# FFN weights quantised in natural layout on ScalarE and turned as signs on TensorE, in a GNN + linear attention + ternary FFN layer

## Chip, cores and metric

The kernel runs on one core of a Trainium2 chip. Times are device microseconds of that core. Engines are named as in the profile: PE is TensorE, ACT ScalarE, DVE VectorE, POOL GpSimd, SP the engine that issues the DMAs.

## Reference

```python
xn = layernorm(x)                                   # x: 1250 x 512
msg = segment_sum(xn[src], dst, 1250)               # 20000 edges
h = xn @ W_self + (msg / max(deg, 1)) @ W_neigh + b
h = where(h >= 0, h, 0.01 * h);  h = h / max(norm(h), 1e-12)
q, k, v = split(xn @ w_qkv)                         # 8 heads of 64
qf, kf = elu(q) + 1, elu(k) + 1
att = (qf @ (kf.T @ v)) / (qf @ sum(kf) + 1e-6)
x = x + h + att @ w_proj + b_proj
def quantised(w):                                   # groups of 128 along the input axis
    s = mean(abs(w), group) + 1e-5
    return clip(round(w / s), -1, 1) * s
y = layernorm(x)
x = x + (silu(y @ quantised(w_gate).T) * (y @ quantised(w_up).T)) @ quantised(w_down).T    # FFN width 1408
```

## The kernel before

Rows of x are worked on in ten tiles of 128 nodes (the last has 98). Five hand-written instruction streams, one an engine, run side by side and meet only at semaphores; each engine takes its instructions strictly in the order written. Stages, in time:

1. *K and V* (to about 85 us): layer norm, transposes, K and V projections. DVE and ACT also sum the absolute values of the FFN weights from their natural layout (`piece`, 33 units of 128x512); from the sums DVE makes the scales `sc` and their inverses `rinv`, both 128 x 132: one column for each unit and group of 128.
2. *Q and attention* (to about 140 us). At step `RINV_AT` PE transposes `rinv`, ACT copies it out, and SP writes it to `inverse_scale_rows` in HBM.
3. *Mix loop*: ten tiles of the output projection (`node_rows(i, PROJ_, ...)`, line 1469). Beside tiles 4, 7 and 9 stands one *count window* (`count_window`, line 1403): DVE builds one-hot rows of the edges (`lo_hot` line 1075, `key_hot` line 1079, both f16), PE multiplies them (line 1408) into a table of edge counts, and ACT copies the table out (`counts_out`, line 699). There are 40 windows. Heads of windows are built two windows ahead; further rounds go through two tail slots that PE frees.
4. *Neighbour loop* (lines 1474 to 1479): ten tiles of xn @ W_neigh, one window beside each of the first nine. ACT takes each tile out of PSUM (line 722), DVE the low part (line 1068).
5. *Message loop* (lines 1524 to 1537): for each tile s a window, the self rows (line 1488), a window, the messages (count table times neighbour rows, line 1495) in three parts with a window between the first two, and the transposes of the normed rows of tile s-2 (line 1299). On DVE tile s has three windows, `hidden_node` (ends with `kf`, line 1184) and `add_normed` (ends with the variance, line 1197). On ACT it has the norm (lines 755, 758), the standard deviation (line 763), the bias written into the PSUM bank of the next self rows (`biased_bank`, line 750), and the messages out of PSUM (line 743). PE's `self_rows(d)` waits for `bias_set` for tiles 2 to 7.
6. *FFN*: eleven blocks of 128 FFN columns, each over three chunks of nodes. It reads the ternary weights back from HBM, and its per-group scales come from `sc` as it takes the products out of PSUM.

The ternary weights are made beside stages 3 to 5, in 33 *units* (22 of gate and up, 11 of down). Before the change the host gives a second copy of the FFN weights, transposed (`ffn_T`, input axis on the partitions). For unit u, SP loads it into `raw_f` (line 462) and the inverse scales, repeated over all partitions, into `rinv_bc` (line 465); POOL multiplies the two (line 561); ACT adds 1.5 * 2^23, which rounds (line 703), and takes the sign of the rest (line 709) into `t_out`; SP writes it to HBM (line 470). Two buffers of each. ACT does six units in the mix loop, eleven in the neighbour loop and sixteen, two a tile, in tiles 0 to 7 of the message loop.

Of the kernel before, what the change touches and what calls it, by code (L numbers as in the profile page):

```python
# [79 lines left out]
def gnn_mix_ffn_kernel(nc, x, src, dst, W_self, W_neigh, b, w_qkv, w_proj, b_proj, w_gate, w_up, w_down, ffn_T, rinv_rows, t_gu, t_dn, outT):  # L80
    ctx = ExitStack()
    with ctx:
# [56 lines left out]
        t_out = at("t_out", [P, 2, KC, P], BF16, C1)  # L139
        rinvT = at("rinvT", [P, 2, P], F32, C1)  # L140
# [15 lines left out]
        round_c = at("round_c", [P, 2], F32, small + 1984)  # L156

# [64 lines left out]
        rinv_t, rinv_copied, rinv_out = sem("rinv_t"), sem("rinv_copied"), sem("rinv_out")  # L222
        rinv_in = [sem(f"rinv_in{n}") for n in range(2)]
        scaled_f = sem("scaled_f")
        f_in = [sem(f"f_in{n}") for n in range(2)]
        qr_ready, tq_ready = sem("qr_ready"), sem("tq_ready")
# [22 lines left out]
        RINV_BANK = 1  # L249
        RINV_AT = 5  # L250
# [158 lines left out]
        def _(sp):  # L409
# [42 lines left out]
            sp.wait_ge(rinv_copied, 2)  # L452
            sp.dma_start(rinv_rows[0:P, :], rinvT[:, 0, :]).then_inc(rinv_out, 16)
            sp.dma_start(rinv_rows[P:, :], rinvT[0:UNITS_W * KC - P, 1, :]).then_inc(rinv_out, 16)
            sp.wait_ge(rinv_out, 32)
# [16 lines left out]
            for u in range(2):  # L472
                load_raw(u)
            for u in range(UNITS_W):
                spill(u)
                if u + 2 < UNITS_W:
                    load_raw(u + 2)
# [27 lines left out]
        def _(pool):  # L505
# [10 lines left out]
            pool.memset(vx[:, :, :, P:P + 2], 1.0).then_inc(consts, 1)  # L516

# [37 lines left out]

            def scale_raw(u):
                if u >= UNITS_W:
                    return
                pool.wait_ge(f_in[u % 2], 16 * (u // 2 + 1))
                pool.wait_ge(rinv_in[u % 2], 16 * (u // 2 + 1))  # L560
                pool.tensor_tensor(raw_f[:, u % 2], raw_f[:, u % 2], rinv_bc[u % 2][:, :, :], ALU.mult).then_inc(scaled_f, 1)  # L561

            for u in range(UNITS_W):
                scale_raw(u)
# [35 lines left out]
        def _(act):  # L600
# [68 lines left out]
            for s in range(NT + YT_LAG):  # L669
# [625 lines left out]
        def _(pe):  # L1295
# [228 lines left out]
            for s in range(NT):  # L1524
# [10 lines left out]
                if s >= 2:  # L1535
                    normed_T(s - 2)
# [104 lines left out]
```

## Time and profile before

| | us |
|---|---|
| median of 3 runs | 516.08 |
| the three runs | 511.57, 517.14, 516.08 |
| profiled execution, its own time | 513.87 |
| its span in the profile | 511.9 |

The profile is one execution. A group of its rows shows a view: busy time is what an engine spent in instructions, the idle time before an instruction is put down to what released it, and matmuls are pipelined, so the start of the next one tells more than the duration of one.

### The profile page before, as it was taken

The numbers are of one execution on the slowest core, as the hardware profiler recorded it, in microseconds if no ns is written. First come the engines' busy times: TensorE is split into PE (matmuls) and PEld (weight loads), VectorE is DVE, ScalarE is ACT, GpSimd is POOL, SyncE is SP. The second block draws the span as 40 slices with busy tenths as digits, with TensorE's granted clock in tenths as the row PEclk, the third lists the DMA queues.
The fourth block names the chain that finished last, engine by engine and source line by source line (L and its number), as shares of the span: only waits on it lengthen the run. The fifth ranks groups of instructions, "written<-read, shape, count | busy, mean of one in ns | idle before, by whom it ended". The sixth has DMA issues, their size and how long they took to land.

```text
span 511.9 us, 9244 instructions
## 1 busy us (share of the span) xinstructions
PE 465.3 (91%) x2618; PEld 388.8 (76%) x2618; DVE 424.2 (83%) x967; ACT 282.8 (55%) x653; POOL 223.2 (44%) x205
## 2 busy tenths in 40 slices
PE   3999999998969788879988988999999999999994
PEld 2788787798827456648777767887899999999984
DVE  5858643666894699979888889879999999999996
ACT  5386466324103234554645545437777778877772
POOL 3229202600512213323123212101799999999994
PEclk9999999999987899998999998999999999999998
DMA  8956440200323414454343333111111100010005
GB/s 307 378 186 207 123 123 2 82 7 2 102 53 121 135 47 148 130 152 147 105 115 104 104 105 107 63 61 41 42 33 31 32 24 19 22 33 10 3 2 200
DMA packets 34704, 47.44 MB, mean 93 GB/s; under 512 B 2898, under 2 KB 18294, under 8 KB 34648
## 3 DMA queue, kind: packets, MB, share of 16 engines
q1 hardware_dynamic: 34376, 46.42, 28.5%
q8 instruction: 25, 0.41, 0.3%
q10 hardware_dynamic: 272, 0.36, 0.2%
q14 instruction: 31, 0.25, 0.2%
HBM read 39.81 MB, written 6.95 MB: 91 GB/s over the span
## 4 chain that ended last, share of the span: by engine, by line
PE 61%; DVE 21%; issue 8%; DVEq 4%; ACT 4%; DMA 1%; SPq 0%
PE ps L1309 22%; PE ps L1562 19%; PE ps L1578 10%; DVE key_hot L1079 6%; PE ps L1408 3%; PE ps L1495 3%; DVE lo_hot L1075 3%; PE ps L1325 1%; DVEq L1075 1%; PE ps L1299 1%; DMA raw_w<-in_L_mix_w_qkv 1%; DVEq L1079 1%; DVE stats L890 1%; PE ps L1396 1%; DVE x_sb L1194 1%
## 5 line engine op out<-in xcount | busy, mean ns | idle before, releaser
L561 POOL TENSOR_TENSOR raw_f<-raw_f,rinv_bc 128x512 f32<-128x512 f32 x33 | 44.5, 1351 | 146.3 <-DMA rinv_bc<-inverse_scale_rows 146.3
L1562 PE MATMUL ps<-xnT_h,t_w 128*128 128x384 f32 (+2 forms) x264 | 94.2, 357 | 1.2 <-DVE gate_s L1237 0.9
L1562 PE MATMUL ps<-xnT_l,t_w 128*128 128x384 f32 (+2 forms) x264 | 92.8, 352 | 0.0
L1309 PE MATMUL ps<-w_h,xnT_h 128*128 128x512 f32 (+1 forms) x160 | 69.1, 432 | 14.8 <-ACT ps L750 10.0
L1079 DVE TENSOR_SCALAR key_hot<-iota,edge 125x320 f16<-125x320 f16 x244 | 78.3, 361 | 0.1
L586 POOL TENSOR_TENSOR accT<-down_s,accT 128x512 f32<-128x512 f32 (+2 forms) x62 | 68.2, 1102 | 9.9 <-ACT down_s L810 8.9
L1075 DVE TENSOR_TENSOR lo_hot<-iota,edge 125x256 f16<-125x256 f16 x122 | 56.7, 465 | 11.8 <-issue 9.7
L1309 PE MATMUL ps<-w_l,xnT_h 128*128 128x512 f32 (+1 forms) x160 | 66.1, 413 | 0.0
L1309 PE MATMUL ps<-w_h,xnT_l 128*128 128x512 f32 (+1 forms) x160 | 65.3, 408 | 0.0
L1237 DVE SCALAR_TENSOR_TENSOR gate_s<-ps,sc,gate_s 128x512 f32<-128x512 f32 (+2 forms) x99 | 63.6, 643 | 1.1 <-ACT gate_s L810 0.5
L1237 DVE SCALAR_TENSOR_TENSOR up_s<-ps,sc,up_s 128x512 f32<-128x512 f32 (+2 forms) x99 | 63.5, 641 | 0.0
L1408 PE MATMUL ps<-key_hot,lo_hot 125*128 125x320 f16 x244 | 45.0, 308 | 12.3 <-DVE key_hot L1079 12.0
L1562 PEld LDWEIGHTS ps<-xnT_h,t_w 128*128 128x128 f32 x264 | 49.7, 188 | 7.1 <-DVE gate_s L1237 1.2
L1562 PEld LDWEIGHTS ps<-xnT_l,t_w 128*128 128x128 f32 x264 | 49.7, 188 | 3.6
L1495 PE MATMUL ps<-pn_h,cnt_h 128*128 128x258 f32 (+3 forms) x200 | 51.1, 293 | 0.0
L577 POOL TENSOR_TENSOR up_s<-gate_s,up_s 128x512 f32<-128x512 f32 (+2 forms) x33 | 36.2, 1096 | 33.2 <-DVE up_s L1237 33.0
L1309 PEld LDWEIGHTS ps<-w_h,xnT_h 128*128 128x128 f32 (+1 forms) x160 | 31.4, 196 | 24.8 <-ACT ps L750 11.2
L1578 PE MATMUL ps<-hT_h,t_d 128*128 128x512 f32 (+2 forms) x132 | 46.9, 355 | 3.0 <-issue 3.0
L810 ACT ACTIVATE down_s<-ps,sc 128x512 f32<-128x512 f32 (+2 forms) x62 | 37.8, 609 | 20.5 <-PE ps L1578 18.8
L1495 PE MATMUL ps<-pn_l,cnt_h 128*128 128x256 f32 (+1 forms) x200 | 48.9, 282 | 0.0
L1578 PE MATMUL ps<-hT_l,t_d 128*128 128x512 f32 (+2 forms) x132 | 46.4, 351 | 0.0
L1237 DVE SCALAR_TENSOR_TENSOR accT<-ps,sc,accT 128x384 f32<-128x384 f32 (+2 forms) x70 | 44.1, 639 | 1.6 <-PE ps L1578 1.6
(168 smaller groups left out, 1012.2 us busy)
## 6 DMA issues: line engine op xcount, KB each, us to landing
raw_f<-ffn_transposed SPq DMA_DIRECT2D x33, 256.0 KB, 3.0
rinv_bc<-inverse_scale_rows SPq DMA_DIRECT2D x33, 256.0 KB, 3.5
piece<-in_L_ffn_w_gate SPq DMA_DIRECT2D x11, 256.0 KB, 3.6
piece<-in_L_ffn_w_up SPq DMA_DIRECT2D x11, 256.0 KB, 3.2
piece<-in_L_ffn_w_down SPq DMA_DIRECT2D x11, 256.0 KB, 3.4
ternary_gate_up<-t_out SPq DMA_DIRECT2D x22, 128.0 KB, 1.7
tb_w<-ternary_gate_up SPq DMA_DIRECT2D x11, 256.0 KB, 2.9
raw_w<-in_L_mix_w_qkv SPq DMA_DIRECT2D x8, 256.0 KB, 5.6
```

Source lines behind the costliest of these rows:

```text
L561: pool.tensor_tensor(raw_f[:, u % 2], raw_f[:, u % 2], rinv_bc[u % 2][:, :, :], ALU.mult).then_inc(scaled_f, 1)
L577: pool.tensor_tensor(up_s[:, full_of(t) % 3, 0:w], gate_s[:, full_of(t) % 2, 0:w], up_s[:, full_of(t) % 3, 0:w], ALU.mult).then_inc(hid_re ...
L586: pool.tensor_tensor(acc_rows(t, slot), down_s[:, (add_turn(t, slot) - 1) % 3, 0:c1 - c0], acc_rows(t, slot), ALU.add).then_inc(added, 1)
L810: act.activation(dest, group_rows(t, slot), ACT.Copy, scale=scale_of(t, slot)).then_inc(act_ev, 1)
L1075: dve.tensor_tensor(lo_hot[0:UK, m:m + PAIR, :], iota[0:UK, 0:P].unsqueeze(1).to_broadcast([UK, PAIR, P]), edge[0:UK, 0, bass.ds(c, PAIR)] ...
L1079: last = dve.tensor_scalar(key_hot[0:UK, m + n, :], iota[0:UK, :], float(w * KEYS), edge[0:UK, 1, bass.ds(c + n, 1)], ALU.add, ALU.is_equal)
L1237: dve.scalar_tensor_tensor(out=dest, in0=group_rows(t, slot), scalar=scale_of(t, slot), in1=dest, op0=ALU.mult, op1=ALU.add).then_inc(dve_ ...
L1309: last = pe.matmul(out_, lhs(ql), rhs(qr), start=(n == 0 and not onto), stop=(n == 3 * len(pairs) - 1), skip_group_check=onto)
L1408: last = pe.matmul(ps[:, bank, 0:KEYS], lo_hot[0:UK, m + n, :], key_hot[0:UK, m + n, :], start=False, stop=False, skip_group_check=True)
L1495: return pe.matmul(ps[0:ROWS[d], M_BANK + half, at_:at_ + wide], cnt[ql][d % CNT_PAIRS][0:ROWS[s], s, 0:ROWS[d]], pn[qr][0:ROWS[s], s, fir ...
L1562: last = pe.matmul(group_rows(t, slot), t_w[:, j % 3, part, n, :], xnT[q][:, n, c0:c1], start=(q == 0), stop=(q == 1))
L1578: last = pe.matmul(group_rows(t, slot), t_d[(j - 1) % 3][:, n, :], hT[q][(j - 1) % 3][:, c0:c1], start=(q == 0), stop=(q == 1))
```

## The change

The second host copy, the inverse scales in HBM, their transposes and the POOL products go. A unit is now loaded as the host gives it, with the output feature on the partitions. There the inverse scale is a column: ACT scales and rounds in one step, four instructions of 128x128, one a group (`rounded`). The sign goes to a new buffer `t_nat` in bf16 (`ternary`). PE turns it with four matmuls against a bf16 identity into PSUM (`weight_T`), and ACT copies it from there to `t_out` (`turned`). `raw_f` has three buffers instead of two. POOL makes the identity `ident16` at the start.

The steps of a unit are spread: in slot n, ACT copies out unit n-2, takes the sign of unit n and rounds unit n+2, and PE turns unit n-1. The mix loop has eight slots (none beside tiles 0 to 3, then 1, 1, 1, 1, 2, 2), the neighbour loop nine, the message loop sixteen. In the mix and neighbour loops units go to PSUM banks 0 and 1 in turn; from unit 16 on all use bank 3, so that `weight_T(u)` waits until ACT has copied out unit u-1. Unit 16 and the odd groups `weight_T(LOOP_UNITS + 2 * s - 1)` stand behind the self rows of tile s, the even ones behind the second part of the messages.

```diff
-        raw_f = at("raw_f", [P, 2, KC, P], F32, C0)
-        rinv_bc = [at(f"rinv_bc{n}", [P, KC, P], F32, at_) for n, at_ in enumerate((C0 + 4096, C1 + 2048))]
+        raw_f = at("raw_f", [P, 3, KC, P], F32, C0)
+        t_nat = at("t_nat", [P, 2, KC, P], BF16, C1)
+        t_out = at("t_out", [P, 2, KC, P], BF16, C1 + 2048)
...
+        MIX_SLOTS = [0] * MIX_FIRST + [1, 1, 1, 1, 2, 2]
+        FREE_BANK = 3
+        def weight_bank(u):
+            return T_BANK + u % 2 if u < LOOP_UNITS - 1 else FREE_BANK
...
             def load_raw(u):
-                if u >= 2:
-                    sp.wait_ge(tq_ready, u - 1)
-                sp.dma_start(raw_f[:, u % 2], ffn_T[u].rearrange("p (k n) -> p k n", k=KC)).then_inc(f_in[u % 2], 16)
-                if u >= 2:
-                    sp.wait_ge(scaled_f, u - 1)
-                sp.dma_start(rinv_bc[u % 2][:, :, :], rinv_rows[KC * u:KC * (u + 1), :].partition_broadcast(P)).then_inc(rinv_in[u % 2], 16)
+                if u >= 3:
+                    sp.wait_ge(tn_ready, u - 2)
+                sp.dma_start(raw_f[:, u % 3], ffn_weight(u)).then_inc(f_in[u % 3], 16)
...
+            pool.wait_ge(consts, 1)
+            pool.tensor_copy(ident16[:, :], ident[:, :]).then_inc(ident_set, 1)
...
-                pool.tensor_tensor(raw_f[:, u % 2], raw_f[:, u % 2], rinv_bc[u % 2][:, :, :], ALU.mult).then_inc(scaled_f, 1)
...
             def rounded(u):
-                act.wait_ge(scaled_f, u + 1)
-                act.activation(raw_f[:, u % 2], raw_f[:, u % 2], ACT.Identity, bias=round_c[:, 0:1]).then_inc(qr_ready, 1)
+                act.wait_ge(f_in[u % 3], 16 * (u // 3 + 1))
+                for c in range(KC):
+                    last = act.activation(raw_f[:, u % 3, c, :], raw_f[:, u % 3, c, :], ACT.Identity,
+                                          bias=round_c[:, 0:1], scale=rinv[:, KC * u + c:KC * u + c + 1])
+                last.then_inc(qr_ready, 1)
 
             def ternary(u):
                 act.wait_ge(qr_ready, u + 1)
                 if u >= 2:
+                    act.wait_ge(ft_done, u - 1)
+                act.activation(t_nat[:, u % 2], raw_f[:, u % 3], ACT.Sign, bias=round_c[:, 1:2]).then_inc(tn_ready, 1)
+
+            def turned(u):
+                if u < 0:
+                    return
+                act.wait_ge(ft_done, u + 1)
+                if u >= 2:
                     act.wait_ge(spilled[u % 2], 16 * (u // 2))
-                act.activation(t_out[:, u % 2], raw_f[:, u % 2], ACT.Sign, bias=round_c[:, 1:2]).then_inc(tq_ready, 1)
+                act.activation(t_out[:, u % 2], ps[:, weight_bank(u), :].rearrange("p (k n) -> p k n", k=KC), ACT.Copy
+                               ).then_inc(tq_ready, 1)
...
+            def weight_T(u):
+                if u < 0:
+                    return
+                if u == 0:
+                    pe.wait_ge(ident_set, 1)
+                pe.wait_ge(tn_ready, u + 1)
+                if u < 2:
+                    pe.wait_ge(yl_ready, NT - 1 + u)
+                elif u < LOOP_UNITS - 1:
+                    pe.wait_ge(tq_ready, u - 1)
+                else:
+                    pe.wait_ge(tq_ready, u)
+                for k in range(KC):
+                    last = pe.matmul(ps[:, weight_bank(u), k * P:(k + 1) * P], t_nat[:, u % 2, k, :], ident16[:, :],
+                                     start=True, stop=True, skip_group_check=True)
+                last.then_inc(ft_done, 1)
```

The order on ACT in one tile of the message loop, before. Line 699 copies a count table out, 703 and 709 round and take the sign of a unit, 755 and 758 are the norm, 734 the transposed normed rows, 763 the deviation, 750 the bias bank, 743 the messages.

```order
L703 ACTIVATE raw_f<-raw_f,round_c 128x512
L699 ACTIVATE cnt_h_70<-ps 128x10x32
L755 ACTIVATE junk,col<-kf 128x512
L758 ACTIVATE col<-col 128x1
L709 ACTIVATE t_out<-raw_f,round_c 128x512
L699 ACTIVATE cnt_h_70<-ps 128x10x32
L734 ACTIVATE xnT_h<-ps 128x4x128
L703 ACTIVATE raw_f<-raw_f,round_c 128x512
L763 ACTIVATE col<-mv_113,eps_c 128x1
L750 ACTIVATE ps<-b_bc 128x512
L743 ACTIVATE kf<-ps,rdeg 128x512
L709 ACTIVATE t_out<-raw_f,round_c 128x512
```

The same tile now (line numbers are those of the changed kernel: 684 for 699, 759 and 762 for the norm, 738, 767, 754, 747 for 734, 763, 750, 743).

```order
L699 ACTIVATE t_nat<-raw_f,round_c 128x512
L684 ACTIVATE cnt_h_70<-ps 128x10x32
L759 ACTIVATE junk,col<-kf 128x512
L762 ACTIVATE col<-col 128x1
L691 ACTIVATE raw_f<-raw_f,round_c,rinv 128x128 x4
L707 ACTIVATE t_out<-ps 128x512
L699 ACTIVATE t_nat<-raw_f,round_c 128x512
L684 ACTIVATE cnt_h_70<-ps 128x10x32
L738 ACTIVATE xnT_h<-ps 128x4x128
L767 ACTIVATE col<-mv_111,eps_c 128x1
L754 ACTIVATE ps<-b_bc 128x512
L747 ACTIVATE kf<-ps,rdeg 128x512
```

Between the norm and the bias bank there stood a sign, a count copy, a transposed copy and a rounding; now there stand four small roundings, a copy out of PSUM, a sign, a count copy and the transposed copy.

PE in the same loop, around the transposes of the normed rows, before (1495 are messages, 1299 the transposes):

```order
L1495 MATMUL ps<-pn_h,cnt_h_70 128x256
L1495 MATMUL ps<-pn_l,cnt_h_70 128x256
L1299 MATMUL ps<-ident,xn 128x128 x4
L1495 MATMUL ps<-pn_h,cnt_h_70 128x256
L1495 MATMUL ps<-pn_l,cnt_h_70 128x256
```

and now (1518 are messages, 1307 the transposes, 1455 the signs being turned):

```order
L1518 MATMUL ps<-pn_h,cnt_h_71 128x256
L1518 MATMUL ps<-pn_l,cnt_h_71 128x256
L1455 MATMUL ps<-ident_120,t_nat 128x128 x4
L1307 MATMUL ps<-ident,xn 128x128 x4
L1518 MATMUL ps<-pn_h,cnt_h_71 128x256
```

The group of four stands ahead of the transposes of the normed rows, and with its waits it holds back everything that follows on PE.

## Rows read from the trace of the kernel before

**Rows 1.** The page: span, then busy us (share of span) and instructions.

```profile
span 511.9 us, 9244 instructions
...
PE 465.3 (91%) x2618; PEld 388.8 (76%) x2618; DVE 424.2 (83%) x967; ACT 282.8 (55%) x653; POOL 223.2 (44%) x205
```

**Rows 2.** Busy time by stretch, columns as the first row names them.

```profile
core 0: us, PE busy (x) PEld busy (x) DVE busy (x) ACT busy (x) POOL busy (x), PEclk, DMA share, GB/s
142.80:182.80 40.00, 29.99 (x119) 17.36 (x119) 28.13 (x80) 7.66 (x12) 8.29 (x6) 0.83 0.33 99
182.80:224.00 41.20, 37.35 (x200) 26.93 (x198) 40.27 (x118) 20.48 (x37) 10.01 (x7) 1.00 0.42 128
224.00:254.00 30.00, 26.64 (x176) 21.26 (x176) 24.28 (x68) 15.46 (x30) 8.08 (x6) 0.94 0.43 127
254.00:327.60 73.60, 64.65 (x455) 55.32 (x456) 65.06 (x179) 37.52 (x82) 15.60 (x12) 0.95 0.34 105
```

**Rows 3.** Timeline of VectorE in one neighbour tile: start, us, instruction.

```profile
196.84 0.50 DVE L1079 TENSOR_SCALAR key_hot<-iota,edge 125x320 f16<-125x320 f16 x2
...
197.60 1.54 DVE L1079 TENSOR_SCALAR key_hot<-iota,edge 125x320 f16<-125x320 f16 x2
```

**Rows 4.** Timeline of GpSimd in the same tile.

```profile
197.47 1.36 POOL L561 TENSOR_TENSOR raw_f<-raw_f,rinv_bc 128x512 f32<-128x512 f32 x1 [2.56 <-DMA rinv_bc<-inverse_scale_rows]
```

**Rows 5.** Line 1079 over the run: min/median/max ns, first and last start.

```profile
L1079 DVE TENSOR_SCALAR key_hot<-iota,edge x244: 285/293/1404, 133.4 to 330.0; 125x320 f16<-125x320 f16 x122
```

**Rows 6.** List of waits: who for whom, total us, times, longest.

```profile
PE ps L1408 <- DVE key_hot L1079: 12.0, 17, 2.2
...
PE ps L1309 <- ACT ps L750: 10.0, 6, 2.5
```

**Rows 7.** Timeline of TensorE, count windows of the neighbour loop.

```profile
185.67 0.18 PE L1418 MATMUL ps<-zero 128*128 128x2 f16 x1
185.71 1.25 PE L1408 MATMUL ps<-key_hot,lo_hot 125*128 125x320 f16 x8
...
189.68 0.18 PE L1418 MATMUL ps<-zero 128*128 128x2 f16 x1
...
198.75 0.18 PE L1418 MATMUL ps<-zero 128*128 128x2 f16 x1
...
203.43 0.18 PE L1418 MATMUL ps<-zero 128*128 128x2 f16 x1
```

**Rows 8.** Timeline of TensorE, transposes between messages.

```profile
273.28 0.60 PE L1299 MATMUL ps<-ident,xn 128*128 128x128 f32 x4
273.63 0.37 PE L1495 MATMUL ps<-pn_h,cnt_h 128*128 128x256 f32 x1
```

**Rows 9.** Line 1299 over the run: min/median/max ns, first and last start.

```profile
L1299 PE MATMUL ps<-ident,xn x120: 246/273/447, 7.2 to 360.5; 128*128 128x128 f32 x108, 98*128 98x98 f32 x12
```

**Rows 10.** Groups of ScalarE by form: busy us, mean ns, idle before.

```profile
L612 ACT ACTIVATE piece<-piece 128x128 f32<-128x128 f32 x88 | 25.9, 308 | 0.0
L703 ACT ACTIVATE raw_f<-raw_f,round_c 128x512 f32<-128x512 f32 x33 | 23.7, 717 | 18.8 <-POOL raw_f L561 18.8
...
L743 ACT ACTIVATE kf<-ps,rdeg 128x512 f32<-128x512 f32 x8 | 5.4, 673 | 1.4 <-PE ps L1515 1.4
...
L722 ACT ACTIVATE pn_h<-ps 128x512 fp32r<-128x512 f32 x9 | 5.4, 597 | 15.4 <-PE ps L1309 15.4
```

**Rows 11.** Timeline of all engines, message tiles 2 to 4.

```profile
254.03 0.50 PE L1309 MATMUL ps<-w_h,xnT_h 128*128 128x512 f32 x1 [1.05 <-ACT ps L750]
...
272.40 1.53 DVE L1184 SCALAR_TENSOR_TENSOR kf<-kf 128x512 f32<-128x512 f32 x1
...
273.96 0.63 ACT L755 ACTIVATE junk<-kf 128x512 f16<-128x512 f32 x1 [2.58 <-DVE kf L1184]
...
274.82 0.71 ACT L709 ACTIVATE t_out<-raw_f,round_c 128x512 bf16<-128x512 f32 x1
...
278.31 0.50 PE L1309 MATMUL ps<-w_h,xnT_h 128*128 128x512 f32 x1 [2.14 <-ACT ps L750]
```

More of the change, by code:

```diff
@@ L221, in gnn_mix_ffn_kernel @@
         abs_act, abs_dve, rinv_ready = sem("abs_act"), sem("abs_dve"), sem("rinv_ready")
[L222 to L226, printed above, removed]
+        f_in = [sem(f"f_in{n}") for n in range(3)]
+        qr_ready, tn_ready, ft_done, tq_ready = sem("qr_ready"), sem("tn_ready"), sem("ft_done"), sem("tq_ready")
+        ident_set = sem("ident_set")
         tw_ready, td_ready = sem("tw_ready"), sem("td_ready")
@@ L288, in gnn_mix_ffn_kernel, with mix_slots @@
         MIX_FIRST = 4
-        MIX_UNITS = NT - MIX_FIRST
-        P_UNITS = 11
+        MIX_SLOTS = [0] * MIX_FIRST + [1, 1, 1, 1, 2, 2]
+        MIX_UNITS = sum(MIX_SLOTS)
+        P_UNITS = NT - 1
         LOOP_UNITS = MIX_UNITS + P_UNITS
+        FREE_BANK = 3
+        def weight_bank(u):
+            return T_BANK + u % 2 if u < LOOP_UNITS - 1 else FREE_BANK
+        def mix_slots(i):
+            return range(sum(MIX_SLOTS[:i]), sum(MIX_SLOTS[:i + 1]))
         STEPS = [(j, c) for j in range(FT + 1) for c in range(CH)]
@@ L470, in spill @@
                 sp.dma_start(home, t_out[:, u % 2].rearrange("p k n -> p (k n)")).then_inc(spilled[u % 2], 16)
-            for u in range(2):
+            for u in range(3):
                 load_raw(u)
[L474 to L477, printed above, removed]
+            for u in range(UNITS_W + 2):
+                if u + 3 < UNITS_W:
+                    load_raw(u + 3)
+                if u >= 2:
+                    spill(u - 2)
             def load_t(j):
@@ L707, in ternary, with weight_slot @@
                 if u >= 2:
-                    act.wait_ge(spilled[u % 2], 16 * (u // 2))
-                act.activation(t_out[:, u % 2], raw_f[:, u % 2], ACT.Sign, bias=round_c[:, 1:2]).then_inc(tq_ready, 1)
-            def quantised(u):
-                rounded(u)
-                ternary(u)
-            for u in range(MIX_UNITS):
-                quantised(u)
-                if u + MIX_FIRST in MIX_WINDOWS:
-                    counts_out(MIX_WINDOWS[u + MIX_FIRST])
+                    act.wait_ge(ft_done, u - 1)
[4 more added lines that the diff above has]
+                act.wait_ge(ft_done, u + 1)
+                if u >= 2:
+                    act.wait_ge(spilled[u % 2], 16 * (u // 2))
+                act.activation(t_out[:, u % 2], ps[:, weight_bank(u), :].rearrange("p (k n) -> p k n", k=KC), ACT.Copy
+                               ).then_inc(tq_ready, 1)
+            def weight_slot(n):
+                turned(n - 2)
+                ternary(n)
+                rounded(n + 2)
+            act.wait_ge(rinv_ready, 1)
+            for u in range(2):
+                rounded(u)
+            for i in range(MIX_FIRST, NT):
+                for n in mix_slots(i):
+                    weight_slot(n)
+                if i in MIX_WINDOWS:
+                    counts_out(MIX_WINDOWS[i])
             for i in range(NT):
@@ L1432, in count_window @@
                           skip_group_check=True).then_inc(a_done, 1)
+            def weight_T(u):
+                if u < 0:
+                    return
+                if u == 0:
[11 more added lines that the diff above has]
+                last.then_inc(ft_done, 1)
             pe.wait_ge(w_ready, Q_ - 1)
@@ L1469, in _ @@
                     node_rows(i, PROJ_, K_BANK + i % 2, yT).then_inc(mix_done, 1)
+                    for n in mix_slots(i):
+                        weight_T(n - 1)
                     if i in MIX_WINDOWS:
```

61 lines of the change are left out of this document (21 added, 40 removed).

## The prediction, made before the changed kernel was run

> **What bounds the kernel now.** I read the header of the page first: the span is 511.9 us, TensorE (PE) is busy for 91% of it, VectorE (DVE) for 83%, ScalarE (ACT) for 55%, GpSimd (POOL) for 44% [rows 1]. That is an average, so the busy time by stretch came next. The change touches only the part between about 142.8 and 330 us: the mix loop (142.8 to 182.8), the neighbour loop (182.8 to 224), and the message loop (224 to 345.8). In the mix loop PE is busy 30.0 of 40 us. In the neighbour loop DVE is busy 40.3 of 41.2 us: DVE is the bound. In the six message tiles from 254 to 327.6 PE has 64.7 of 73.6 us, DVE 65.1 and ACT 37.5 [rows 2]. What follows after 345.8 (the FFN) is left alone.
>
> Then the timeline of DVE. Its instruction pair that makes key_hot takes 0.50 us, and once in each neighbour tile 1.54 us [rows 3]. POOL's product of a raw weight with its inverse scales starts at 197.47 and lasts 1.36 us; DVE's long pair starts at 197.60 and its excess is 1.04 us [rows 4]. The same line shows it over the whole run: median 293 ns, maximum 1404 [rows 5]. I walked through DVE's timeline of the loops beside POOL's: all seven long pairs of the neighbour loop, and the twelve long instructions of the six message tiles, lie on a POOL product (7 and 12 products, rows 2). So a POOL product holds DVE up for about 0.8 to 1.04 us, in a stretch in which DVE is what the others wait for.
>
> The list of waits says who pays: PE waits 12.0 us in 17 times for key_hot, and 10.0 us in 6 times for the bank that ACT fills with the bias (line 750), one time for each message tile [rows 6]. That bank is late since ACT fills it only after the variance from DVE.
>
> **What the change takes away.** The 33 POOL products go, with 33 loads of inverse scales and the two transposes of them. Each DVE stall goes with its product.
>
> *Start.* Two transposes and a wait of 0.25 us on PE at 102 us, some 0.7 us between two matmul groups. DVE's queue of features is close behind, so I take 0.5, between 0 and 0.7.
>
> *Mix loop.* Six products, five of which meet DVE at work, and its excess on them is 5.1 us (three long pairs, and one over two products). PE waits there for key_hot, so up to 5.1 us comes back. Against it stand seven added groups of transposes, and the third count window, where PE now comes later (two groups, and a wait for the sign of unit 6, which ACT has some 0.6 us late by the durations below), so that its tail slots are freed later and about half of its 2.0 us is lost again. I take 3.7; the ends are 1 and 5.1.
>
> *Neighbour loop.* One tile takes 4.68 us from one count window to the next (198.75 to 203.43); the tile without a stall took 4.01 (185.67 to 189.68), and that is PE's own work [rows 7]. DVE without its stall needs 4.68 - 1.03 = 3.65. So PE becomes the bound, at 4.01 plus one group of transposes.
>
> **What the change adds on PE.** 33 groups of four 128-column matmuls with 16-bit operands. The trace has no such group. Nearest is the group of four f32 transposes of 128 columns: it starts at 273.28 and the next matmul starts at 273.63, so it holds PE for 0.35 us [rows 8]. From below, eight count matmuls (also 16-bit, 320 columns) take 1.25 us with their tail [rows 7], 0.16 each, so 0.06 for 128 columns and 0.25 us a group. From above, if nothing overlapped, four times the median of such a transpose, 273 ns [rows 9], 1.1 us. I take 0.3, nearest to the f32 group. The neighbour loop is then 9 x 4.31 = 38.8 instead of 41.2: 2.4 us less.
>
> A rule bears on this: the Trainium skill (TensorE: Matmul & The Clock Gate, Part 4: PE-mode transpose) gives about 275 ns for a 128x128 bf16 transpose inside a kernel. Taken as time that PE is held, that would be 1.1 us a group and the change would lose. The row above speaks against that reading: four f32 ones hold PE for 0.35 us together. It is the third rival below.
>
> **What it adds on ACT.** Before, a unit costs a rounding and a sign, 0.717 us each. Now rounding is four 128x128 instructions with a scale and a bias from SBUF. The nearest row is line 612, 128x128, 308 ns, with no operand pointer; a scale pointer costs 673 - 597 = 76 ns on 128x512; and the row of the old rounding less 384 columns at 0.8 ns gives 0.40, with the scale 0.48 [rows 10]. Neighbours on ACT overlap by about 0.1 us, so 0.39 each and 1.57 for four, between 1.2 and 2.9 (four times the old one). Added is also a copy out of PSUM, 0.597 us alone and 0.5 in sequence. A unit costs ACT some 1.4 us more, 33 units 48 us; ACT had 229 us free. In a neighbour tile ACT needs 0.5 + 0.35 + 0.5 + 0.63 + 1.57 = 3.6 us of 4.3. It fits: what PE's transposes of a tile wait for (sign and copy) is done 1.6 us after the window of the tile before, and PE's own projection takes 2.8. The raw load of the unit is issued one tile ahead, 3.0 us plus the semaphore against 4.3.
>
> *Message loop, first two tiles (224 to 254).* PE is busy nearly throughout after the first 2.3 us, so it gains only the wait of 1.05 us for the bias bank at 254.03 [rows 11], and pays four groups, 1.2: +0.2.
>
> *Message tiles 2 to 7 (254 to 327.6).* They take 12.27 us each. DVE's excess on the twelve products is 9.3 us, 1.55 a tile: DVE alone would do a tile in 10.7. PE's own work is 64.65 / 6 = 10.8, and with two groups of transposes 11.4, of which some 0.5 is matmuls at the lower clock (0.95 granted in the stretch) that a PE without gaps may not have. The third bound is new: a ring through ACT. PE's second group of a tile needs PSUM bank 3 back, that is ACT's copy of the unit before, and this stands on ACT behind the norm and a rounding. From the end of kf on DVE (273.93) ACT takes 0.86 for the norm (273.96 to 274.82), then 1.57 and 0.5: PE may go on at kf + 3.0. From there to the self rows of the next tile it needs the 2.9 us of now (273.28, rows 8, to the start of its wait, 278.31 - 2.14) and 0.3, so it is there at kf + 6.2, where it is 278.31 - 273.93 = 4.4 now [rows 11]. Queued behind PE's waiting group are the transposes of the normed rows, the last third of the messages and a count window; ACT waits for the end of the messages. Going round (copy, PE's rest of the tile, self rows, second window, its counts out on ACT, norm, rounding, copy) I get 10.7 us. So the three bounds are 10.7 by DVE, 10.7 by the ring and 10.9 to 11.4 by PE. I take 11.1 a tile: 66.6 instead of 73.6, 7.0 less. Ends: 10.7 (9.4 less) and 12.27 (nothing).
>
> *Tile 8* has one group more: +0.3. The last spill is late by some microseconds against the loop, but the tile of weights that PE needs at 345.8 has more than 4 us of slack. FFN: no term.
>
> **Sum.** -0.5 - 3.7 - 2.4 + 0.2 - 7.0 + 0.3 = -13.1 us. The profiled execution took 513.87 us (span 511.9 and 2 us around it), so 500.8. The median of the three runs shown is 516.08, 0.4% more; scaled, 503.
>
> **Rivals.**
> 1. *The ACT ring becomes the bound.* For it: three bounds within 0.5 us, in-order waits on three engines, and each hop of a semaphore uncounted. Against it: ACT has half its time free. A message tile of 12.2 instead of 11.1 gives 6.6 us back: 509.6.
> 2. *The clock comes back too.* PE ran at the lower clock after its gaps in the mix loop (0.83 granted over 40 us) and in the message loop (0.95) [rows 2]. The means stand for 40 x 0.17 x 2 = 13.6 and 73.6 x 0.05 x 2 = 7.4 us at half speed, up to half of which is lost time; if smaller gaps leave PE at the high level, I put the return at half of that again, some 5 us: 498. Against it: PE still waits for key_hot in the mix loop.
> 3. *Slower: the transposes are not pipelined.* Each 128x128 matmul holds PE for its full 273 ns, 1.1 us a group. A neighbour tile is then 5.1 (+4.8 over the nine), a message tile 13.0 by PE (+4.4 over the six), tiles 0, 1 and 8 +4.4, less 1.5 that the mix loop and the start still gain: +12, 528. It decides from 0.78 us a group on (13.1 + 27 x 0.3 us of gain over 27 exposed groups). Against it: rows 8.
> 4. *The stalls stay*, since something other than POOL's product stretches DVE. Then DVE's 4.68 and 12.27 stay, the transposes hide in PE's gaps, and it is 516. Against it: every long instruction lies on a product, and none elsewhere in these loops.
>
> **How the numbers follow.** Forecast 0.58, rival 1 0.18, rival 2 0.10, rival 3 0.07, rival 4 0.07. A measurement of this kernel tells about 1% from no change. Faster by over 1% (under 510.9) hold the forecast, rival 2 and most of rival 1: 0.82. Within 1%: rival 4 and the rest of rival 1, 0.11. Slower 0.07. The range: below, the short ends of all terms (another 6 us and some clock) give 495; above, rival 1 with a mix loop that gains 1 gives 512. 495 to 513.
>
> **What would show it.** Right: no key_hot pair over 0.6 us between 142 and 330; neighbour windows 4.3 us apart; bias fills 11.1 us apart; PE's waits for line 750 gone, with short waits for ACT's copy out of PSUM instead. A group of four at 0.3 us; a rounding at 0.45 to 0.5 us. Wrong: long DVE instructions without POOL; neighbour tiles at 4.7; message tiles at 12 with PE waiting for the copy or the sign.

## The result, and the profile after

The changed kernel takes 499.95 us in the median of four runs (498.62 to 502.86) beside 516.61 for the kernel before (four runs, 511.57 to 517.79): ratio 0.970, 95% interval 0.963 to 0.977. Forecast were 503 us, range 495 to 513. The profiled execution is the slowest of the four, 502.86 us with a span of 501.0; a second profile of the same kernel has a span of 498.4, and the sum of the prediction (511.9 - 13.1 = 498.8) lies between.

The page of the changed kernel, span and busy time:

```profile
span 501.0 us, 9600 instructions
...
PE 465.9 (93%) x2748; PEld 392.9 (78%) x2748; DVE 399.5 (80%) x967; ACT 326.6 (65%) x783; POOL 178.8 (36%) x173
```

Against [rows 1] PE has the same busy time, DVE 25 us less, POOL 44 less, ACT 44 more. Busy time by stretch, from the first count window on:

```profile
core 0: us, PE busy (x) PEld busy (x) DVE busy (x) ACT busy (x) POOL busy (x), PEclk, DMA share, GB/s
144.10:179.40 35.30, 28.24 (x148) 17.01 (x147) 22.50 (x76) 21.36 (x49) 0.00 (x0) 0.90 0.27 72
179.40:217.60 38.20, 38.20 (x236) 28.95 (x235) 34.03 (x118) 30.56 (x71) 0.00 (x0) 1.00 0.34 94
217.60:248.50 30.90, 27.59 (x194) 22.30 (x192) 20.89 (x73) 19.20 (x43) 0.00 (x0) 0.94 0.20 57
248.50:315.70 67.20, 64.31 (x508) 55.74 (x505) 55.85 (x179) 53.63 (x128) 0.00 (x0) 1.00 0.22 65
```

These answer [rows 2]. In the neighbour loop PE is now busy all the time. In message tiles 2 to 7 DVE is busy for 55.9 us where it was for 65.1, and PE was granted a clock of 1.00 instead of 0.95.

The line of key_hot over the run, and the groups of the new work between 142 and 330 us (busy us, mean ns of one, idle before):

```profile
L1087 DVE TENSOR_SCALAR key_hot<-iota,edge x244: 291/296/305, 134.7 to 316.5; 125x320 f16<-125x320 f16 x122
```

```profile
L691 ACT ACTIVATE raw_f<-raw_f,round_c,rinv 128x128 f32<-128x128 f32 x132 | 54.0, 484 | 0.7 <-DMA raw_f<-in_L_ffn_w_up 0.7
...
L699 ACT ACTIVATE t_nat<-raw_f,round_c 128x512 bf16<-128x512 f32 x33 | 23.7, 717 | 0.0
L707 ACT ACTIVATE t_out<-ps 128x512 bf16<-128x512 f32 x33 | 19.3, 584 | 1.9 <-PE ps L1455 1.8
L1455 PE MATMUL ps<-ident,t_nat 128*128 128x128 bf16 x132 | 12.8, 221 | 4.8 <-ACT t_out L707 3.8 <-ACT t_nat L699 1.0
```

The maximum of key_hot fell from 1404 ns [rows 5] to 305: no stall of it is left. A rounding takes 484 ns where 480 was forecast, a copy out of PSUM 584 where 597 was. PE's waits between 142 and 334 us:

```profile
PE ps L1416 <- DVE key_hot L1087: 8.5, 15, 2.1
PE ps L1455 <- ACT t_out L707: 3.8, 6, 0.9
PE ps L1455 <- ACT t_nat L699: 1.0, 1, 1.0
```

Of [rows 6] the 12.0 us for key_hot are 8.5 now, the 10.0 us for the bias bank are gone, and six waits for ACT's copy out of PSUM have come.

A group of four transposes holds PE for 0.23 us, read from one start to the next:

```profile
182.23 0.40 PE L1455 MATMUL ps<-ident,t_nat 128*128 128x128 bf16 x4
182.46 0.17 PE L1426 MATMUL ps<-zero 128*128 128x2 f16 x1
```

By stage, with one rule for all kernels (the first row ends where the first count window opens, the others at the closing row of a count window, tile 8 at the last message, the last at the end of the span), in us of one profiled execution each. The last three columns are kernels of experiments 1, 2 and 5; the profile of "three moves" is the fastest of its eight executions:

| stage | forecast | before | changed | changed, again | products left out | turn left out | three moves |
|---|---|---|---|---|---|---|---|
| start | -0.5 | 142.8 | 144.1 | 142.0 | 142.3 | 141.5 | 141.7 |
| mix loop | -3.7 | 40.0 | 35.3 | 35.4 | 33.5 | 33.4 | 34.0 |
| neighbour loop | -2.4 | 40.6 | 38.3 | 38.3 | 36.7 | 36.7 | 38.3 |
| message tiles 0, 1 | +0.2 | 29.4 | 30.9 | 30.9 | 28.6 | 28.8 | 28.3 |
| message tiles 2 to 7 | -7.0 | 74.8 | 67.2 | 67.2 | 66.8 | 67.4 | 66.9 |
| tile 8 | +0.3 | 17.7 | 17.9 | 17.9 | 17.9 | 17.7 | 17.9 |
| FFN | 0 | 166.6 | 167.4 | 166.7 | 166.6 | 166.7 | 166.6 |
| span | -13.1 | 511.9 | 501.0 | 498.4 | 492.3 | 492.1 | 493.6 |

The wait of 1.05 us for the bias bank at 254.03 [rows 11] falls into tiles 2 to 7 by this rule; the forecast counted it with tiles 0 and 1. Together the two rows were forecast at -6.8 and are -6.1.

### The profile page after: what moved, and what is told of

The parts are those of the page before. It is cut to its first block, busy times and chain, and to the rows that moved or that the text cites. A ratio compares the mean times of both kernels' runs of the same rounds, so it can differ in the third digit from the quotient of the medians.

```text
span 501.0 us, 9600 instructions
## 1 busy us (share of the span) xinstructions
PE 465.9 (93%) x2748; PEld 392.9 (78%) x2748; DVE 399.5 (80%) x967; ACT 326.6 (65%) x783; POOL 178.8 (36%) x173
## 4 chain that ended last, share of the span: by engine, by line
PE 67%; DVE 16%; issue 6%; ACT 6%; DVEq 3%; DMA 2%; SPq 0%; ACTq 0%
PE ps L1317 23%; PE ps L1590 20%; PE ps L1606 10%; PE ps L1416 5%; PE ps L1518 4%; DVE key_hot L1087 3%; PE ps L1307 1%; DVE lo_hot L1083 1%; PE ps L1333 1%; DMA raw_w<-in_L_mix_w_qkv 1%; PE ps L1455 1%; DVE stats L898 1%; PE ps L1404 1%; ACT raw_f L691 1%; DVE x_sb L1202 1%
## 5 line engine op out<-in xcount | busy, mean ns | idle before, releaser
L1083 DVE TENSOR_TENSOR lo_hot<-iota,edge 125x256 f16<-125x256 f16 x122 | 51.3, 421 | 22.9 <-issue 13.3
L1317 PE MATMUL ps<-w_h,xnT_h 128*128 128x512 f32 (+1 forms) x160 | 67.3, 421 | 1.4 <-DVE xnT_l L925 1.4
L1317 PE MATMUL ps<-w_l,xnT_h 128*128 128x512 f32 (+1 forms) x160 | 64.7, 404 | 0.0
L1087 DVE TENSOR_SCALAR key_hot<-iota,edge 125x320 f16<-125x320 f16 x244 | 62.1, 296 | 0.1
L691 ACT ACTIVATE raw_f<-raw_f,round_c,rinv 128x128 f32<-128x128 f32 x132 | 54.0, 484 | 0.7 <-DMA raw_f<-in_L_ffn_w_up 0.7
L1416 PE MATMUL ps<-key_hot,lo_hot 125*128 125x320 f16 x244 | 43.7, 305 | 8.5 <-DVE key_hot L1087 8.5
L684 ACT ACTIVATE cnt_h<-ps 128x320 fp32r<-128x320 f32 x40 | 17.2, 431 | 34.2 <-PE ps L1439 34.2
```

Of the source, the lines that this page charges most:

```text
L691: last = act.activation(raw_f[:, u % 3, c, :], raw_f[:, u % 3, c, :], ACT.Identity, bias=round_c[:, 0:1], scale=rinv[:, KC * u + c:KC * u ...
L1083: dve.tensor_tensor(lo_hot[0:UK, m:m + PAIR, :], iota[0:UK, 0:P].unsqueeze(1).to_broadcast([UK, PAIR, P]), edge[0:UK, 0, bass.ds(c, PAIR)] ...
L1087: last = dve.tensor_scalar(key_hot[0:UK, m + n, :], iota[0:UK, :], float(w * KEYS), edge[0:UK, 1, bass.ds(c + n, 1)], ALU.add, ALU.is_equal)
L1317: last = pe.matmul(out_, lhs(ql), rhs(qr), start=(n == 0 and not onto), stop=(n == 3 * len(pairs) - 1), skip_group_check=onto)
L1416: last = pe.matmul(ps[:, bank, 0:KEYS], lo_hot[0:UK, m + n, :], key_hot[0:UK, m + n, :], start=False, stop=False, skip_group_check=True)
```

## The experiments

Twelve kernels ran in three groups of four, each group on one chip with the kernel before: the two that change POOL's product, the product left out and the doubled transposes in the first; the changed kernel again, the single rounding, no transposes and the earlier copy in the second; the last four in the third. All ratios are to the kernel before of the same group. In the first and the third group the changed kernel did not run.

**1. Is it POOL's product that stalls DVE?** First, the product left out of the kernel before, with nothing added:

```diff
...
-            for u in range(UNITS_W):
-                scale_raw(u)
...
-                act.wait_ge(scaled_f, u + 1)
-                act.activation(raw_f[:, u % 2], raw_f[:, u % 2], ACT.Identity, bias=round_c[:, 0:1]).then_inc(qr_ready, 1)
+                act.wait_ge(f_in[u % 2], 16 * (u // 2 + 1))
+                act.wait_ge(rinv_in[u % 2], 16 * (u // 2 + 1))
+                act.activation(raw_f[:, u % 2], raw_f[:, u % 2], ACT.Identity, bias=round_c[:, 0:1], scale=32.0).then_inc(qr_ready, 1)
```

> The kernel before, with POOL's 33 products left out: ACT rounds as soon as the raw weight has come, times 32 in place of the inverse scale, so the ternary weights are not the reference's. Nothing is added. Theory (POOL's products hold DVE up, and what waits for DVE): no long key_hot pair between 142 and 330 us; neighbour tiles from 4.68 down to about 4.0 us (9 tiles, -5 to -6), message tiles 2 to 7 from 12.3 down to 10.8 (-8 or -9), mix loop -3 to -5, the first message tiles about -1; in all -17 to -20 us, some 498 beside 516. Rival (the stalls come from something else, as the traffic of the loads, which all stay here): long pairs stay and the time stays at 516. Rival (DVE is behind the products only in part, and PE or ACT soon takes over): half of it, about -9.

Measured: 493.56 us, ratio 0.958 (0.953 to 0.963). That is 21.7 us, a little more than the 17 to 20 expected. Then the reverse, a product put back into the changed kernel:

```diff
...
+            for u in range(UNITS_W):
+                pool.wait_ge(f_in[u % 3], 16 * (u // 3 + 1))
+                pool.tensor_tensor(raw_f[:, u % 3], raw_f[:, u % 3], ones_f[:, 0:1].unsqueeze(1).to_broadcast([P, KC, P]), ALU.mult).then_inc(scaled_f, 1)
...
-                act.wait_ge(f_in[u % 3], 16 * (u // 3 + 1))
+                act.wait_ge(scaled_f, u + 1)
```

> The changed kernel with a POOL product put back: each raw weight (128x512 f32, in place) times a column of ones, ahead of its rounding. The result is unchanged. Theory (the product is what stalls DVE): 33 stalls of about 0.8 to 1.0 us are back on DVE; neighbour tiles 4.24 to about 4.7 us (+4), message tiles 11.2 to 12.3 (+6), mix loop +3 to +5; in all +11 to +15, some 513. Rival (the gain came from elsewhere: less traffic, other order): within 2 us of the changed kernel, 500 to 502.

Measured: 513.92 us, ratio 0.999 (0.995 to 1.003): the whole gain is gone. The timeline of this run, first POOL, then DVE in the same neighbour tile:

```profile
188.82 1.04 POOL L559 TENSOR_TENSOR raw_f<-raw_f,ones_f 128x512 f32<-128x512 f32 x1 [5.82 <-DMA raw_f<-in_L_ffn_w_up]
```

```profile
188.86 1.30 DVE L1092 TENSOR_SCALAR key_hot<-iota,edge 125x320 f16<-125x320 f16 x2
```

The pair of 0.50 us takes 1.30 where it meets the product. The loads of inverse scales stayed in the first run and are absent from the second, so they are not the cause. One thing blurs the second run: ACT's rounding waits for POOL too, and PE's waits for the transposes' operands and banks rose from 4.8 to 8.7 us. The third run has a POOL instruction with one operand from SBUF:

```diff
-                pool.tensor_tensor(raw_f[:, u % 3], raw_f[:, u % 3], ones_f[:, 0:1].unsqueeze(1).to_broadcast([P, KC, P]), ALU.mult).then_inc(scaled_f, 1)
+                pool.tensor_scalar(raw_f[:, u % 3], raw_f[:, u % 3], 1.0, None, ALU.mult).then_inc(scaled_f, 1)
```

> As the run with the product put back, but POOL multiplies by a constant (tensor_scalar, one operand from SBUF), also 128x512 f32 in place. If any large f32 instruction of POOL on SBUF holds DVE up, the time is that of the product put back, about 513, and DVE has long pairs again. If only an instruction with two operands does it, the time is that of the changed kernel, about 500, and no pair of DVE is longer than 0.6 us.

Measured: 513.46 us, ratio 0.996 (0.993 to 1.000). The time is as with two operands, and yet neither of the two expected pictures is right: DVE is held, but less. Added up over the timelines, its instructions lose 14.1 us under the 33 POOL instructions, beside 18.1 us with two operands, and no single one loses more than 0.43 us, beside 0.87. PE's waits for the transposes' operands and banks are 9.2 us. So this run tells how POOL holds DVE; how much of its time comes from that, and how much from ACT waiting for POOL, is open.

```profile
194.76 1.53 POOL L559 TENSOR_SCALAR raw_f<-raw_f 128x512 f32<-128x512 f32 x1 [2.57 <-DMA raw_f<-in_L_ffn_w_gate]
...
194.86 0.85 DVE L1092 TENSOR_SCALAR key_hot<-iota,edge 125x320 f16<-125x320 f16 x2
...
195.64 0.41 DVE L1088 TENSOR_TENSOR lo_hot<-iota,edge 125x256 f16<-125x256 f16 x1
195.98 0.62 DVE L1092 TENSOR_SCALAR key_hot<-iota,edge 125x320 f16<-125x320 f16 x2
```

Under this POOL instruction of 1.53 us DVE loses 0.35 and 0.12 us and works on between.

**2. What do the transposes cost?** All of them left out (the signs are copied from SBUF, unturned), and doubled:

```diff
-                    weight_T(MIX_UNITS + i - 1)
...
-                act.activation(t_out[:, u % 2], ps[:, weight_bank(u), :].rearrange("p (k n) -> p k n", k=KC), ACT.Copy
+                act.activation(t_out[:, u % 2], t_nat[:, u % 2], ACT.Copy
```

> The changed kernel without PE's transposes: ACT copies the signs from SBUF as they are, so the weights are not turned and the output is not the reference's. This is the price of the 33 groups with the waits that hang on them. Theory (0.22 us a group where PE is the bound): neighbour tiles 4.24 to 4.0 (-2.0), message tiles 11.2 to 10.7 (-3, of which 0.45 a tile by the groups and the rest by the wait for ACT's copy), tiles 0 and 1 -1.5, mix loop -1, tile 8 -0.3: -8 us. Rival (the DVE chain is right behind PE): -3 to -4. Rival (transposes not pipelined, 1.1 us a group): -25.

Measured: 493.68 us, ratio 0.960 (0.956 to 0.964), beside 499.64 and 0.971 (0.967 to 0.975) for the changed kernel on the same chip. So the price is 6.0 us where 8 was expected, in the profiles 2.0 in the mix loop, 1.6 in the neighbour loop, 2.1 in tiles 0 and 1, and nothing in tiles 2 to 7. ACT does all its added work in this run, and its stages from the first window to the FFN take 184.0 us together, those of the run without products 183.4: so the 44 us more on ACT are hidden where PE waits for none of them. (The copy takes 621 ns from SBUF here and 584 from PSUM in the changed kernel.)

```diff
-                for k in range(KC):
+                for k in [*range(KC), *range(KC)]:
                     last = pe.matmul(ps[:, weight_bank(u), k * P:(k + 1) * P], t_nat[:, u % 2, k, :], ident16[:, :],
```

> The changed kernel, but PE turns each unit twice (eight 128-column matmuls in place of four, the second four over the same bank). Theory (a group of four holds PE for 0.22 us): neighbour tiles 4.24 to 4.46 (+2.0 over nine), message tiles +0.44 each (+2.6 over six), tiles 0 and 1 +0.9, mix loop +0.8, tile 8 +0.2: +6.5, some 506.5. Rival (they fit in PE's waits): 0 to +2. Rival (a matmul of 128 columns holds PE for its full duration, 0.27 us): 33 groups at 1.1 us, +20 to +30.

Measured: 503.07 us, ratio 0.977 (0.972 to 0.982), some 3 us above the changed kernel of the other two groups, where 6.5 was expected. The neighbour loop is 1.9 us longer in the profile, 0.21 a group, where 2.0 was expected. Tiles 2 to 7 grow by 0.5 instead of 2.6. Both runs say that PE is not the bound of these tiles.

**3. Does the ring through ACT bound the message tiles?** The changed kernel itself ran beside the next two:

> The changed kernel once more, as the measure for the small differences of the runs beside it. Theory: 499 to 501 us, some 16 to 17 below the kernel before; the start of the first count window, 1.25 us late in the first profile, moves by a microsecond from run to run in both directions.

Measured: 499.64 us (498.03 to 500.47). First the rounding as one instruction:

```diff
-                for c in range(KC):
-                    last = act.activation(raw_f[:, u % 3, c, :], raw_f[:, u % 3, c, :], ACT.Identity,
-                                          bias=round_c[:, 0:1], scale=rinv[:, KC * u + c:KC * u + c + 1])
-                last.then_inc(qr_ready, 1)
+                act.activation(raw_f[:, u % 3], raw_f[:, u % 3], ACT.Identity, bias=round_c[:, 0:1],
+                               scale=rinv[:, KC * u:KC * u + 1]).then_inc(qr_ready, 1)
```

> The changed kernel with the rounding as one 128x512 instruction (the scale of the unit's first group for all four, so the ternary weights are not the reference's). ACT saves about 0.95 us a unit (4 x 0.42 in sequence against 0.72), 31 us in all. Theory (the ring through ACT bounds the message tiles by the waits of 0.4 to 0.9 us for its copy out of PSUM): those waits go, message tiles 11.3 to about 10.8, in all -3 to -4 us against the changed kernel. Rival (DVE and PE are as close, at 10.7): waits go over to DVE's key_hot, -0 to -1 us. Neighbour tiles stay at 4.24 by both.

Measured: 500.49 us, ratio 0.974 (0.969 to 0.978); no gain. Tiles 2 to 7 take 67.2 us once more, and PE's waits for the copy are still there. First ACT's wait for kf in the changed kernel, then both waits in this run:

```profile
ACT junk L759 <- DVE kf L1192: 5.0, 6, 1.0
```

```profile
ACT junk L757 <- DVE kf L1190: 10.0, 6, 1.8
...
PE ps L1453 <- ACT t_out L705: 2.9, 5, 0.7
```

ACT is earlier by its saved time and then waits the longer for kf from DVE, 10.0 us instead of 5.0, behind which the norm, the rounding and the copy stand. The mix loop and tiles 0 and 1 did gain 1.2 and 2.5 us in the profile, but its FFN stage is 2.4 us longer, and the last issue of an output transfer takes 2.30 us in it and 0.42 in the changed kernel. Whether all its runs lose that there is open. Then the order on ACT alone:

```diff
-                if s < SCALED_FIRST:
-                    rounded(LOOP_UNITS + 2 * s + 2)
                 if s <= SCALED_FIRST:
                     turned(LOOP_UNITS + 2 * s - 1)
+                if s < SCALED_FIRST:
+                    rounded(LOOP_UNITS + 2 * s + 2)
```

> The changed kernel with one line moved in ACT's message loop: the copy of the turned unit out of PSUM stands ahead of the rounding of the next unit, not behind it. Nothing is left out. Theory (PE waits 0.4 to 0.9 us in a tile for that copy since it is queued behind four roundings of 0.4 us): six waits go, in all 3.8 us, message tiles 11.3 to 10.7, -3 to -4 us against the changed kernel. Rival (the next of three close bounds takes it over): -0 to -1 us, with PE's waits now for key_hot, the messages' copy or the sign.

Measured: 499.06 us, ratio 0.970 (0.966 to 0.974), beside 499.64: no difference that the error lets one see. The waits for the copy are gone; tiles 2 to 7 take 67.4 us, and PE waits for the bias bank, ACT for kf:

```profile
ACT junk L759 <- DVE kf L1192: 9.9, 6, 1.8
...
PE ps L1317 <- ACT ps L754: 1.7, 4, 0.4
```

My theory (the ring) fell here: lighter PE, lighter ACT and an earlier copy all leave the tile at 11.2 to 11.4 us. The kernel before without its products, with none of the new work, takes 66.8 us for these tiles as well. What stays the same in all these runs is DVE's work.

**4. Is DVE the bound of tiles 2 to 7?** DVE's timeline in one tile of the changed kernel:

```profile
269.09 0.17 DVE L1164 RECIPROCAL rdeg<-col 128x1 f32<-128x1 f32 x1
270.34 0.43 DVE L1083 TENSOR_TENSOR lo_hot<-iota,edge 125x256 f16<-125x256 f16 x1 [1.09 <-issue]
...
272.66 0.55 DVE L1216 TENSOR_SCALAR xn<-x_sb,mv,col 128x512 f32<-128x512 f32 x1
273.52 0.42 DVE L1083 TENSOR_TENSOR lo_hot<-iota,edge 125x256 f16<-125x256 f16 x1 [0.31 <-issue]
...
275.76 0.69 DVE L1192 SCALAR_TENSOR_TENSOR kf<-kf 128x512 f32<-128x512 f32 x1
276.69 0.42 DVE L1083 TENSOR_TENSOR lo_hot<-iota,edge 125x256 f16<-125x256 f16 x1 [0.24 <-issue]
```

Ahead of each window DVE idles and waits for no engine that the profile shows ("issue"): 1.09, 0.31 and 0.24 us. Before the change, behind the stretched kf of 1.53 us [rows 11], the next instruction followed at once:

```profile
273.85 0.41 DVE L1075 TENSOR_TENSOR lo_hot<-iota,edge 125x256 f16<-125x256 f16 x1
```

The waits of DVE in the six tiles, before (254 to 327.6) and changed (248.5 to 315.7):

```profile
DVE lo_hot L1075 <- issue: 7.0, 9, 1.2
```

```profile
DVE lo_hot L1083 <- issue: 9.9, 18, 1.2
```

Nine idle times have become eighteen. The direct test leaves one DVE instruction out of these tiles:

```diff
-                step(dve.bn_stats(stats[0:r, s, :], x_sb[0:r, d, :]))
+                if d not in BIASED:
+                    step(dve.bn_stats(stats[0:r, s, :], x_sb[0:r, d, :]))
```

> The changed kernel without DVE's bn_stats of 0.69 us in message tiles 2 to 7 (the mean and variance of these tiles are then those of an earlier tile, so the output is not the reference's). Theory (DVE is the bound there, PE at 10.7 to 10.9 is next): a tile from 11.3 to 10.8, -3 us in all. Rival (DVE has slack, and PE with its wait for ACT's copy or ACT is the bound): 11.3 stays.

Measured: 497.84 us, ratio 0.971 (0.968 to 0.975). In its profile tiles 4 to 7 take 10.63, 10.70, 10.64 and 10.59 us instead of 11.36, 11.44, 11.08 and 10.59 (tile 4 is the first behind a tile without statistics; tiles 2 and 3 are as they were): up to 0.7 us less for 0.69 us of DVE, and PE waits for ACT for no more than 1.2 us in all of the six tiles:

```profile
PE ps L1456 <- ACT t_out L707: 1.2, 2, 0.6
```

So DVE was the bound of tiles 4 to 6, and PE with its transposes is next, at 10.6, where tile 7 was already. Over the six tiles that is 1.9 us, where 3 was expected. The other test was a real version, a move on DVE to cover the gap of 1.09:

```diff
                 beside = loop_windows(s)
+                if s >= 2:
+                    layer_norm2(s - 2)
                 for w in beside[:-2]:
                     tail_rows_of(w)
...
-                if s >= 2:
-                    layer_norm2(s - 2)
```

> The changed kernel with DVE's normalisation of tile s-2 (a reciprocal and a 128x512 of 0.55 us) moved ahead of the first window of message tile s; nothing is left out. There DVE now idles 1.09 us between the small reciprocal of the degrees and the first lo_hot (no engine is waited for; ahead of the other two windows, behind an instruction of 0.55 to 0.69 us, it is 0.24 to 0.32). Theory (DVE alone bounds message tiles 2 to 7: 9.4 us of work and 2.0 of such gaps, since the tile stayed at 11.2 to 11.4 in every run that made PE or ACT lighter): the long gap shrinks to 0.3 to 0.5, tiles go from 11.3 to 10.8, where PE is next; -3 us against the changed kernel. Rival (the bound is the ring between PE and ACT): tiles stay at 11.2 to 11.4, 0.

Measured: 499.57 us, ratio 0.974 (0.971 to 0.977); tiles 2 to 5 take 11.4 to 11.5 us, tiles 2 to 7 67.5 together, beside 67.2. A miss: the gap went, and a wait for the deviation that ACT makes behind its sign and copies took its place.

```profile
DVE col L1212 <- ACT col L767: 4.3, 6, 0.9
```

By the number alone this is the rival's outcome. The row shows why it does not decide: in this order DVE waits for ACT, so the gap can't be had by this move alone. In the run with ACT's copy first, too, part of DVE's idle time changed its name, to 6.1 us of "issue" and 4.1 us of waiting for PE's count matmuls, while the tiles kept their length. So it is shown that DVE's work stands on the path that bounds these tiles; that its gaps do is argued from their sum, and no run took one away without putting a wait in its place.

**5. A version with the moves together.** Both moves (ACT's copy first, DVE's normalisation ahead), with no new edit:

> Both moves in the changed kernel: DVE's normalisation ahead of the first window, and ACT's copy out of PSUM ahead of the rounding; nothing is left out. Theory (three bounds close together, each hidden by the other): together they give more than either alone, message tiles at 10.7 to 10.8 and no wait of PE for the copy; -3.5 to -5 us against the changed kernel, 495 to 496. Rival (the copy first is worth nothing in tiles 2 to 7 once more): as the move on DVE alone.

Measured: 498.38 us, ratio 0.971 (0.969 to 0.974), tiles 2 to 7 67.0 us, 11.0 to 11.3 each. A miss: 495 to 496 was expected, with tiles at 10.7 to 10.8. DVE still waits 3.3 us for ACT's deviation. And with the mix loop's slots moved as well:

```diff
-        MIX_SLOTS = [0] * MIX_FIRST + [1, 1, 1, 1, 2, 2]
+        MIX_SLOTS = [0] * MIX_FIRST + [2, 1, 1, 1, 2, 1]
...
                     for n in mix_slots(i):
-                        weight_T(n - 1)
+                        if n != 1:
+                            weight_T(n - 1)
                     if i in MIX_WINDOWS:
                         count_window(MIX_WINDOWS[i])
+                    if i == MIX_FIRST:
+                        weight_T(0)
```

> As both moves, and the slots of the mix loop as 2, 1, 1, 1, 2, 1 beside tiles 4 to 9 in place of 1, 1, 1, 1, 2, 2, with PE's transposes of unit 0 behind the first window; nothing is left out. ACT idles 7.6 us beside that window and is busy without a gap from 167 to 179 us. Theory: PE's wait of 0.9 us for the sign of unit 6 goes, and the tail of the third window comes earlier; -1 to -2 us more than both moves. Rival (window 2 is held by DVE's tail rounds whatever comes before): 0.

Measured: 497.93 us (495.55 to 498.88), ratio 0.971 (0.968 to 0.973). The wait of 1.0 us for the sign of unit 6 is gone, the mix loop takes 34.0 us instead of 35.4, and the span is 493.6. But that profile is the fastest of its eight executions, the median is 0.45 us below that of both moves where 1 to 2 was expected, and the ratio to the kernel before is that of the changed kernel, 0.971 on another chip. So it is not shown to be faster.

## Why the prediction came out right, and where it did not

*What goes.* The mechanism (a product holds DVE, and others wait for DVE) is shown from both sides: taking the product away alone gives 21.7 us and leaves no long key_hot pair, putting it back takes all, though a part of that is ACT waiting for POOL. Rival 4 is out.

*The price of a group.* Taken at 0.3 us, measured 0.21 to 0.23 where PE is the bound. Rival 3 (1.1 us) is out: 33 groups would cost 36 us by it, and all of them cost 6.0 with their waits. One matmul of a group lasts 221 ns in the trace, but four in a row hold PE for 0.23 us together. The 275 ns that the Trainium skill (TensorE: Matmul & The Clock Gate, Part 4: PE-mode transpose) gives for a transpose in that engine's transpose mode is a duration as well, and the plain matmuls here, at 221 ns, are of that order; read as time that PE is held, the estimate from it is five times too high.

*Start.* Forecast -0.5, in the first profile +1.3. It is scatter: eleven later profiles of kernels with the change open the first window between 141.4 and 142.0, the run without products, which still has the transposes of the inverse scales, at 142.3, and the kernel before at 142.8.

*Mix loop.* Forecast -3.7, measured -4.7 and -4.6. The stall was worth 6.5, more than the 5.1 that the prediction took as the upper end, and the groups cost 2.0, of which 1.0 is the wait for the sign of unit 6 that the prediction named. Part of it may be the clock, 0.83 before and 0.90 after, the mechanism of rival 2: in two variants with the same mix loop that were granted 0.84 and 0.86 in it, it takes 36.4 and 36.5 us instead of 35.4.

*Neighbour loop.* Forecast 4.31 us a tile and -2.4, measured 4.25 and -2.3. Without transposes a tile takes 4.01 us in four of nine and up to 4.34 in the others, 4.09 in the mean; with them seven take 4.24. So a group costs 0.23 in a tile of 4.01, as its row says, and 0.16 in the mean of all.

*Message tiles 0 and 1.* +1.5 by the table's rule, +0.4 with the bias wait counted as the forecast did, forecast +0.2. Not foreseen was a wait of 0.9 us for ACT's copy in tile 1. The stage's length also goes with the granted clock: in the kernels with one set of transposes and no product it takes 28.3 to 29.4 us where it was granted 1.00, and 29.9 to 30.9 at 0.94.

*Message tiles 2 to 7.* The step that failed. The prediction had "DVE alone would do a tile in 10.7", set the ring at 10.7 and PE at 10.9 to 11.4, and took 11.1 with PE as the bound. A tile takes 11.2 in the mean, but for DVE's sake, as the run without statistics shows. The 1.55 us of excess a tile had been subtracted whole. DVE's busy time did fall by it, 65.1 to 55.9 us; but its idle time grew from 8.5 (73.6 - 65.1) to 11.35 (67.2 - 55.85), 2.85 us or 0.47 a tile. The idle of "issue" alone grew by 2.9, from 7.0 to 9.9: a stretched instruction had covered the gap behind it. DVE's true figure was thus 11.2, not 10.7. So the size was close by luck: PE's estimate happened to lie beside DVE's true bound. And rival 1's waits came as it said (0.4 to 0.7 us, five of them in these tiles) and cost nothing there: taking them away left the time as it was.

*Total.* -13.1 forecast; -10.9 in the first profile, with 2.1 of scatter against it in start and FFN, and -13.5 in the second. In medians the gain is larger, 16.7 us (14.6 on the second chip). The stage table can't show the rest: the kernel before was profiled in an execution of 513.87 us, and its median is 516.61. What its slower executions lose is open. The measured 499.95 lies 3 us below the forecast of 503 and 2 us above the 498 of rival 2, and the granted clock did rise as rival 2 has it, from 0.960 to 0.977 over the whole of an execution to 0.983 to 0.990 on the second chip. In tiles 2 to 7, where it rose from 0.95 to 1.00, DVE is the bound; in the mix loop it can be worth the 1 us seen above. That it explains the rest is not shown, and the number doesn't tell the forecast from rival 2.

## What to carry to other kernels

Price the removal of a stall by the engine's idle time as well as by its busy time: here stretched instructions had hidden gaps behind them, and what was left was the work plus those gaps. Before a wait is repaired, ask whether the engine that it delays has slack: the move that took away PE's 3.8 us of waits for ACT gave nothing measurable, and one DVE instruction of 0.69 us left out gave 0.7 us in each of two tiles and 0.4 in a third, where PE became the bound. Work added to an engine with room (44 us on ACT) is free only while no one waits for its place in the queue; a group on PE cost about 0.2 us where PE was busy all the time, more where it brought a wait of its own (1.0 us in the mix loop, 0.9 in tile 1), and nothing where DVE was the bound.

## What the runs showed that I had not expected

- GpSimd's hold on VectorE depends on the instruction. A two-operand product of 1.04 us stretches a pair by 0.80; a one-operand instruction of 1.53 us takes 0.47 over two pairs, and DVE finishes instructions in between. Over all 33 it is 18.1 us against 14.1, so the one-operand form is no way out. The Trainium skill (SBUF — State Buffer, Who interferes with whom) calls the port pair that DVE and GpSimd share an exclusive lock for the whole instruction; the first case is near that, the second is not, and here the measurement decides.
- Ahead of a window, 0.86 to 1.25 us pass on DVE from the start of the last instruction to the next lo_hot, whatever that instruction takes: behind one of 0.69 us a gap of 0.24 is left, behind one of 0.17 a gap of 1.09. What fills that time is open.
